# Top layers of a recommendation tower: six groups one by one, against three pairs of groups with 256 batch elements an instruction

## The chip, the cores and the metric

The kernel runs on one core of one Trainium2 chip. The metric is the device time of one execution in microseconds (us), the median of several runs. The core's engines run side by side, each with its own instruction stream, and meet at semaphores: TensorE (PE, with its weight loads shown as PEld), VectorE (DVE), ScalarE (ACT), GpSimd (POOL) and SyncE (SP), which only issues DMAs here.

## What is computed

For each of 1024 batch elements 39 embedding rows of 16 numbers are gathered. Two layers of a compressed interaction network (CIN) follow, each followed by a sum over the 16 numbers, and then three dense layers, the *top layers*.

```python
e = stack([tbl_f[ids[:, f]] for f in range(39)], axis=1)      # 1024 x 39 x 16
z = einsum('bmd,bnd->bdmn', X0, Xi).reshape(.., 39 * mi)       # twice: Xi = e, then the result
Xi = einsum('bdp,po->bod', z, W)                               # 128 outputs each time
z = concatenate([X1, X2], axis=1).sum(-1)                      # 1024 x 256
h = concatenate([z, dense_ctx], axis=1)                        # 1024 x 272
h = maximum(h @ W_top1 + b_top1, 0)                            # 512
h = maximum(h @ W_top2 + b_top2, 0)                            # 256
y = h @ W_top3                                                 # 1
```

## The kernel before

**Steps and groups.** The batch runs in 32 steps of 32 elements (`STEP`, 512 columns of element times number). Four steps make a group of 128 elements (`GROUP = 4`, `GB = 128`), so there are eight groups.

**A step.** POOL gathers the embedding rows of step s by ten indirect DMAs (L324); it may run three steps ahead (`EMBS = 3`, L320). ACT and DVE split the rows into three bf16 parts (L533, L666, L538, L671), and DVE turns them (L678). PE selects rows for the pair products with matmuls against 0/1 matrices (`pick_first`, L333, and `pick`, L338). DVE multiplies (L692), ACT and DVE split the products into high and low halves (L559, L704), and PE multiplies them by the first layer's weights (`layer1`, L357 to L366). The work of the first layer for step s is finished in step s+1: a turn of the result (`turn_x1`, L373) and products with the embeddings (`multiply_layers`, L396), whose result ACT copies (L580).

**A group.** When a group's four steps are done, PE runs its second layer (`layer2`, L412) over the next group's steps 1 to 3: 5, 6 and 2 fields in *fill* 0, 1 and 2 of each. `copy_outs` (L588, L590) then writes the group's 256 sums into `outs`, which has room for two groups side by side.

**Top layers.** One unit `u` of `TOPS` takes seven blocks (`MLP = 7`) on PE, one per call of `top_layers(u, i)`: blocks 0 to 3 make the 512 outputs of the first top layer, each with one matmul on the dense inputs (L430, in fp32r) and two in f32 (L433); blocks 4 and 5 the 256 outputs of the second, with four f32 matmuls each (L438); block 6 the last one, with two (L442). Behind each block ACT adds the bias and takes the maximum (L597, L600), or copies y (L602), and SP stores y when a unit is finished (L309).

**What sets the order.** It is written out by hand. Each step has seven places, fill 0 to fill 6, between the other work of PE; `top_block(s, i)` says by the table `TOPS` which block, if any, stands in fill i of step s. In the kernel before, unit u of 0 to 5 is group u, and all seven of its blocks stand in step 4(u+2), that is in steps 8, 12, 16, 20, 24 and 28, which have no second-layer work. Groups 6 and 7 run behind the last step. `TOP_FILLS` says which fills a step with so many blocks uses. The order of a step is: fill 0, `turn_x1`, picks 3 and 4, fill 1, the first half of `multiply_layers`, picks 5 and 6, fill 2, layer 1 of chunk 0, fill 3, the second half, layer 1 of chunks 1 and 2 with fill 4 between, `pick_first` of the next step, two picks, fill 5, layer 1 of chunks 3 and 4, fill 6, layer 1 of chunks 5 and 6.

ACT's stream follows the same fills. The copy of the next step's gathered rows (L533) stands behind fill 1's activation in it, and the copy of the first half of `multiply_layers` (L580), for which PE waits with the second half, stands behind that.

Of the kernel before, what the change touches and what calls it, by code (L numbers as in the profile page):

```python
# [28 lines left out]
GROUP = 4  # L29
GROUPS = STEPS // GROUP  # L30
GB = GROUP * STEP
# [27 lines left out]
MLP1, MLP2 = H1 // P, H2 // P  # L59
MLP = MLP1 + MLP2 + 1  # L60
# [1 line left out]
L2_STEP = sum(L2_FIELDS)  # L62


TOPS = [((g,), {GROUP * (g + 2): 7}) for g in range(GROUPS - 2)] + [((6,), {}), ((7,), {})]
TOP_FILLS = {7: range(7)}


def pair_rows():
# [67 lines left out]
def build(nc, ids, tables, dense, w0a, w0b, w1, wt1, wt1d, wt2, wt3, b1, b2, select_d, own_d, eye_d, out):  # L137
    with ExitStack() as ctx:
# [3 lines left out]
        def bank(name, *shape):  # L142
            return ctx.enter_context(nc.psum_tensor(name, [P, *shape], F32))

        def sem(name):
            return ctx.enter_context(nc.semaphore(name))
# [39 lines left out]
        z_ps = [bank(f"z_ps{i}", COLS) for i in range(ZS)]  # L186
        x1_ps = bank("x1_ps", COLS)
        l2_ps = bank("l2_ps", COLS)
# [2 lines left out]

        def top_bank(u, i):

            return l2_ps[:, 2 * GB:3 * GB] if TOPS[u][1] else z_ps[(MLP * u + i) % 2][:, 0:GB]

        def top_columns(u):

            groups = TOPS[u][0]
            at = groups[0] % 2 * GB
            return slice(at, at + len(groups) * GB), slice(groups[0] * GB, (groups[-1] + 1) * GB)  # L200
# [37 lines left out]
        mlp_done = sem("mlp_done")  # L238
# [23 lines left out]
        def top_block(s, i):  # L262

            for u, (_, steps) in enumerate(TOPS):
                if s in steps and i in TOP_FILLS[steps[s]]:
                    begin = sum(n for at, n in steps.items() if at < s)
                    return u, begin + list(TOP_FILLS[steps[s]]).index(i)
            return None

        def top_blocks_to(s):  # L270

            return sum(n for _, steps in TOPS for at, n in steps.items() if at <= s)

# [7 lines left out]
        def _(sp):  # L281
# [23 lines left out]

            for u in range(len(TOPS)):
                batch = top_columns(u)[1]
                sp.wait_ge(mlp_copied, MLP * (u + 1))
                sp.dma_start(out[batch, :].rearrange("b a -> a b"), y[0:1, batch]).then_inc(stored, 16)  # L309
            sp.wait_ge(stored, 16 * len(TOPS))  # L310

# [18 lines left out]
        def _(pe):  # L330
# [39 lines left out]
            def turn_x1(s):  # L370
                pe.wait_ge(x1_ready, s + 1)
                for g in range(BLOCKS):
                    last = nc.tensor.transpose(x1_ps[:, g * P:(g + 1) * P], x1[:, s % 2, g * P:(g + 1) * P],  # L373
                                               eye[:, :])
                last.then_inc(x1_turned, 1)
# [10 lines left out]
            def multiply_layers(s, half):  # L386
                if half == 0:
                    pe.wait_ge(x1t_ready, s + 1)
                    pe.wait_ge(xb_ready, s + 1)
                else:  # L390
                    pe.wait_ge(prod_ready, 2 * s + 1)
                for i in range(2):
                    g = 2 * half + i
                    for q in range(STRIPS):
                        r = slice(64 * q, 64 * q + 64)
                        last = nc.tensor.matmul(prod_ps[:, q, i * OWNERS * NM:(i + 1) * OWNERS * NM],  # L396
                                                x1t[r, s % 2, g, :],
                                                xb[r, s % 2, g, :, :].rearrange("p b m -> p (b m)"),
                                                start=True, stop=True)
                last.then_inc(prod_done, 1)  # L400

            def layer2(g, begin, end):
                if begin == 0:
                    if g == 0:
                        pe.wait_ge(w1_loaded, 16 * W1_LOADS)
                    pe.wait_ge(prod_ready, 2 * GROUP * (g + 1))
                    if g:
                        pe.wait_ge(outs_ready, g)
                    if top_blocks_to(GROUP * (g + 1)):
                        pe.wait_ge(mlp_copied, top_blocks_to(GROUP * (g + 1)))  # L410
                for m in range(begin, end):
                    last = nc.tensor.matmul(l2_ps[:, 0:GB], w1_sb[:, m, :], prod[:, g % 2, m, :],  # L412
                                            start=m == 0, stop=m == NF - 1)
                if end == NF:
                    last.then_inc(l2_done, 1)

            def top_layers(u, i):
                cols, batch = top_columns(u)
                bank_ps = top_bank(u, i)
                if i == 0:  # L420
                    pe.wait_ge(weights_loaded, 16 * WEIGHT_LOADS)
                    pe.wait_ge(dense_ready, 2)
                    pe.wait_ge(outs_ready, TOPS[u][0][-1] + 1)
                if TOPS[u][1]:
                    if i:
                        pe.wait_ge(mlp_copied, MLP * u + i)
                else:
                    pe.wait_ge(mlp_copied, MLP * u + i - (i not in (MLP1, MLP - 1)))
                if i < MLP1:
                    nc.tensor.matmul(bank_ps, wtd_r[:, i * P:(i + 1) * P], dense_r[:, batch], start=True, stop=False)  # L430
                    for layer in range(2):
                        at = WT1_AT + layer * H1 + i * P
                        last = nc.tensor.matmul(bank_ps, weights[:, at:at + P], outs[:, layer, cols],  # L433
                                                start=False, stop=layer == 1)
                elif i < MLP1 + MLP2:
                    for j in range(MLP1):
                        at = WT2_AT + j * H2 + (i - MLP1) * P
                        last = nc.tensor.matmul(bank_ps, weights[:, at:at + P], h1[:, j, cols],  # L438
                                                start=j == 0, stop=j == MLP1 - 1)
                else:  # L440
                    for j in range(MLP2):
                        last = nc.tensor.matmul(bank_ps[0:1, :], wt3_sb[:, j:j + 1], h2[:, j, cols],  # L442
                                                start=j == 0, stop=j == MLP2 - 1)
                last.then_inc(mlp_done, 1)
# [61 lines left out]
                    pick(s + 1, 2)  # L506
                layer1(s, 6)
            end = STEPS - 1
            top_layers(6, 0)
            turn_x1(end)  # L510
            top_layers(6, 1)
            multiply_layers(end, 0)
            top_layers(6, 2)
            multiply_layers(end, 1)
            top_layers(6, 3)
            layer2(GROUPS - 1, 0, 13)
            top_layers(6, 4)
            layer2(GROUPS - 1, 13, 26)
            top_layers(6, 5)
            layer2(GROUPS - 1, 26, NF)  # L520
            top_layers(6, 6)
            for i in range(MLP):
                top_layers(7, i)

        @block.scalar
        def _(act):
# [56 lines left out]

            def copy_outs(g):
                at = slice(g % 2 * GB, (g % 2 + 1) * GB)
                if g >= 2:
                    act.wait_ge(mlp_done, MLP * (g - 2) + MLP1)
                nc.scalar.copy(outs[:, 0, at], prod[:, g % 2, NF, :])  # L588
                act.wait_ge(l2_done, g + 1)
                nc.scalar.copy(outs[:, 1, at], l2_ps[:, 0:GB]).then_inc(outs_ready, 1)  # L590

            def end_top(u, i):
                cols, batch = top_columns(u)
                bank_ps = top_bank(u, i)
                act.wait_ge(mlp_done, MLP * u + i + 1)
                if i < MLP1:
                    last = nc.scalar.activation(h1[:, i, cols], bank_ps, ACT.Relu, bias=b1_sb[:, i:i + 1])  # L597
                elif i < MLP1 + MLP2:
                    j = i - MLP1
                    last = nc.scalar.activation(h2[:, j, cols], bank_ps, ACT.Relu, bias=b2_sb[:, j:j + 1])  # L600
                else:
                    last = nc.scalar.copy(y[0:1, batch], bank_ps[0:1, :])  # L602
                last.then_inc(mlp_copied, 1)
# [42 lines left out]
                end_fill(s, 6)  # L646
                copy_x1(s)
            end = STEPS - 1
            end_top(6, 0)
            copy_x1t(end)  # L650
            end_top(6, 1)
            copy_prod(end, 0)
            end_top(6, 2)
            copy_prod(end, 1)
            for i in range(3, MLP - 1):
                end_top(6, i)
            copy_outs(GROUPS - 1)
            end_top(6, MLP - 1)
            for i in range(MLP):
                end_top(7, i)  # L660

        @block.vector
        def _(dve):
# [146 lines left out]
```

## Time and profile before

| | us |
|---|---|
| median of 3 runs | 460.38 (459.86 to 460.52) |
| the profiled execution | 459.01 |
| its span | 457.2 |
| PE busy | 423.2 (93%) |
| DVE busy | 324.5 (71%) |
| POOL busy | 304.5 (67%) |
| ACT busy | 231.1 (51%) |

In the trace a matmul of f32 operands is two records of the same line, each with a weight load of its own; a matmul in fp32r or bf16 is one. A row of the timeline holds a start, a duration, the engine, the line and the operation; rows of the same kind that follow each other are merged and counted. Matmuls overlap with the next, so the time one takes is read from start to start. POOL's busy time leaves out the pause between one gather and the next.

### The profile page before, as it was taken

The page shows a single profiled execution, that of the slowest core. Times are in us where ns is not written, and L with a number is a line of the kernel's source. Part 1 is how long each engine was busy: PE and PEld are TensorE (multiplying, and loading weights), DVE is VectorE, ACT ScalarE, POOL GpSimd, SP SyncE. Part 2 cuts the span into 40 slices and gives each one's busy share as a digit, 9 for nine tenths or more (in the row PEclk, how much of TensorE's full clock was granted, in tenths as well). Part 3 has the DMA queues.
Part 4 walks back from the last instruction along what each step waited for, and adds up shares of the span by engine and source line. Part 5 has one row for each costly group of instructions (what it writes and reads, how often), then busy time and mean ns, then how long its engine had stood idle before and what let it go on. Part 6 is the DMA issues. An engine that isn't in the chain of part 4 may idle for free.

```text
span 457.2 us, 7147 instructions
## 1 busy us (share of the span) xinstructions
PE 423.2 (93%) x2536; PEld 287.2 (63%) x2536; DVE 324.5 (71%) x524; ACT 231.1 (51%) x460; POOL 304.5 (67%) x324
## 2 busy tenths in 40 slices
PE   4358778899999999999999999999999999999997
PEld 1025444566677666766676766666676676766796
DVE  2577878688876888688876888588877878588400
ACT  1325544455565556455565556455564556455423
POOL 5777777777777777777777777777777777730000
PEclk9768999799999999999999999999999999999999
DMA  7221222200000000000000000000000000000000
GB/s 202 64 55 31 55 55 54 53 8 6 8 7 9 8 6 6 8 8 8 8 6 8 8 6 8 7 8 8 7 8 7 8 8 6 6 5 2 0 1 2
DMA packets 17811, 8.92 MB, mean 20 GB/s; under 512 B 6568, under 2 KB 16944, under 8 KB 17776
## 3 DMA queue, kind: packets, MB, share of 16 engines
q0 software_dynamic: 10240, 2.58, 6.5%
q1 hardware_dynamic: 7536, 5.88, 4.7%
q8 instruction: 21, 0.34, 0.3%
q14 instruction: 14, 0.11, 0.1%
HBM read 8.43 MB, written 0.00 MB: 18 GB/s over the span
## 4 chain that ended last, share of the span: by engine, by line
PE 80%; POOL 12%; issue 4%; ACT 1%; DMA 1%; DVE 0%; POOLq 0%
PE l_ps L412 17%; POOL emb L324 12%; PE x_ps L366 11%; PE prod_ps L396 9%; PE x_ps L361 8%; PE z_ps L338 7%; PE x_ps L362 6%; PE x_ps L363 6%; PE x_ps L373 3%; PE l_ps L438 3%; PE prod_ps L382 2%; PE l_ps L433 2%; PE z_ps L333 2%; PE x_ps L357 1%; ACT x L565 1%
## 5 line engine op out<-in xcount | busy, mean ns | idle before, releaser
L324 POOL DMA_INDIRECT emb<-in_tables,rows_at x320 | 304.3, 951 | 99.8 <-issue 97.2
L692 DVE TENSOR_TENSOR z_ps<-z_ps,first 128x512 f32<-128x512 f32 x160 | 108.6, 697 | 69.8 <-PE z_ps L338 61.7
L704 DVE TENSOR_TENSOR low<-z_ps,high 128x512 fp32r<-128x512 f32 x128 | 87.9, 686 | 5.6 <-ACT high L559 2.4
L559 ACT CAST high<-z_ps 128x512 fp32r<-128x512 f32 x128 | 74.5, 587 | 34.3 <-DVE z_ps L692 34.0
L412 PEld LDWEIGHTS l_ps<-prod,w_sb 128*128 128x128 f32 x624 | 76.3, 191 | 22.3 <-issue 22.0
L412 PE MATMUL l_ps<-prod,w_sb 128*128 128x128 f32 x624 | 84.8, 282 | 0.0
L366 PE MATMUL x_ps<-products,ws_a 128*128 128x512 f32 x128 | 65.9, 598 | 0.0
L361 PE MATMUL x_ps<-high,ws_h 128*128 128x512 f32 x128 | 61.8, 483 | 0.0
L580 ACT COPY prod<-prod_ps 128x640 f32<-128x640 f32 x64 | 44.4, 694 | 32.5 <-PE prod_ps L396 32.5
L396 PE MATMUL prod_ps<-xb,x1t 64*128 64x160 f32 x512 | 52.4, 323 | 5.5 <-ACT prod L580 3.9
L338 PE MATMUL z_ps<-x,select 64*128 64x512 bf16 (+1 forms) x224 | 50.7, 393 | 6.2 <-DVE small L699 3.7
L362 PE MATMUL x_ps<-high,ws_l 128*128 128x512 f32 x128 | 52.3, 408 | 0.0
L363 PE MATMUL x_ps<-low,ws_h 128*128 128x512 f32 x128 | 52.3, 408 | 0.0
L396 PEld LDWEIGHTS prod_ps<-xb,x1t 64*128 64x128 f32 x512 | 36.8, 186 | 20.5 <-issue 7.7
L565 ACT COPY x<-x_ps 128x512 f32<-128x512 f32 x32 | 18.8, 587 | 49.5 <-PE x_ps L366 49.5
L692 DVE TENSOR_TENSOR products<-z_ps,first 128x512 f32<-128x512 f32 x64 | 42.6, 666 | 0.0
L545 ACT COPY first<-z_ps 128x512 f32<-128x512 f32 x32 | 18.8, 587 | 36.0 <-PE z_ps L333 36.0
L361 PEld LDWEIGHTS x_ps<-high,ws_h 128*128 128x128 f32 x128 | 24.9, 195 | 14.6 <-issue 10.5
L366 PEld LDWEIGHTS x_ps<-products,ws_a 128*128 128x128 f32 x128 | 24.2, 192 | 15.4 <-issue 12.1
L711 DVE TENSOR_TENSOR xb<-prod_ps,own 128x624 f32<-128x624 f32 x32 | 25.8, 805 | 8.7 <-PE prod_ps L382 7.1
L338 PEld LDWEIGHTS z_ps<-x,select 64*128 64x128 bf16 (+1 forms) x224 | 12.8, 94 | 30.1 <-issue 24.5
L363 PEld LDWEIGHTS x_ps<-low,ws_h 128*128 128x128 f32 x128 | 25.1, 196 | 6.2
(61 smaller groups left out, 393.2 us busy)
## 6 DMA issues: line engine op xcount, KB each, us to landing
emb<-in_tables,rows_at POOLq DMA_INDIRECT x320, 2.3
w_sb<-in_w SPq DMA_DIRECT2D x3, 640.0 KB, 4.8
weights<-in_wt SPq DMA_DIRECT2D x2, 512.0 KB, 3.9
w_sb<-in_w SPq DMA_DIRECT2D x1, 576.0 KB, 4.4
select_f<-in_select SPq DMA_DIRECT2D x1, 512.0 KB, 3.4
ws_a<-in_w0a SPq DMA_DIRECT2D x1, 448.0 KB, 4.5
ws_b<-in_w0b SPq DMA_DIRECT2D x1, 448.0 KB, 6.6
dense_f<-in_dense SPq DMA_DIRECT2D x1, 384.0 KB, 7.1
```

Of the source, the lines that this page charges most:

```text
L324: pool.indirect_dma_start(emb[0:rows, s % EMBS, j, :], None, tables, bass.IndirectOffsetOnAxis(ap=rows_at[0:rows, s, j:j + 1].bitcast(U32) ...
L338: nc.tensor.matmul(z_bank(c)[:, :], select[half, 1 + c, :], x3[half, s % 2, :], start=True, stop=True).then_inc(picked, 1)
L361: nc.tensor.matmul(x1_ps[:, :], ws_h[:, c, :], high[:, i, :], start=start, stop=False)
L362: nc.tensor.matmul(x1_ps[:, :], ws_l[:, c, :], high[:, i, :], start=False, stop=False)
L363: last = nc.tensor.matmul(x1_ps[:, :], ws_h[:, c, :], low[:, i, :], start=False, stop=stop)
L366: last = nc.tensor.matmul(x1_ps[:, :], ws_a[:, c, :], products[:, s % 2, c - FULL_AT, :], start=start, stop=stop)
L396: last = nc.tensor.matmul(prod_ps[:, q, i * OWNERS * NM:(i + 1) * OWNERS * NM], x1t[r, s % 2, g, :], xb[r, s % 2, g, :, :].rearrange("p b ...
L412: last = nc.tensor.matmul(l2_ps[:, 0:GB], w1_sb[:, m, :], prod[:, g % 2, m, :], start=m == 0, stop=m == NF - 1)
L559: nc.scalar.copy(by_batch(high[:, i % len(SPLIT), :]), product(c)).then_inc(split_high, 1)
L580: nc.scalar.copy(prod[:, g % 2, :, b:b + STEP // 2].rearrange("p m (q b) -> p m q b", q=STRIPS), prod_ps[:, :, 0:2 * OWNERS * NM].rearrang ...
L692: nc.vector.tensor_tensor(to, product(c), by_batch(first[:, s % 2, :]), ALU.mult).then_inc(made, 1)
L704: nc.vector.tensor_tensor(by_batch(low[:, i % len(SPLIT), :]), product(c), by_batch(high[:, i % len(SPLIT), :]), ALU.subtract).then_inc(sp ...
```

## The change

Only the grouping and the place of the top layers of groups 0 to 5 change. Units 0, 1 and 2 are now the pairs of groups (0, 1), (2, 3) and (4, 5), and each instruction of theirs covers 256 batch elements. The pairs' blocks stand in these places: blocks 0 to 3 of the first pair in fills 0, 1, 3 and 5 of step 12 and blocks 4 to 6 in fills 0, 1 and 3 of step 16; the second pair in the same way in steps 20 and 24; all seven blocks of the third in step 28. Step 8 holds none. Groups 6 and 7 run as before, one by one at the end, as units 3 and 4.

```diff
-TOPS = [((g,), {GROUP * (g + 2): 7}) for g in range(GROUPS - 2)] + [((6,), {}), ((7,), {})]
-TOP_FILLS = {7: range(7)}
+TOPS = [((0, 1), {12: 4, 16: 3}), ((2, 3), {20: 4, 24: 3}), ((4, 5), {28: 7}), ((6,), {}), ((7,), {})]
+TOP_FILLS = {4: (0, 1, 3, 5), 3: (0, 1, 3), 7: range(7)}
...
-            return l2_ps[:, 2 * GB:3 * GB] if TOPS[u][1] else z_ps[(MLP * u + i) % 2][:, 0:GB]
+            return l2_ps[:, 2 * GB:4 * GB] if TOPS[u][1] else z_ps[(MLP * u + i) % 2][:, 0:GB]
...
-            top_layers(6, 0)
+            top_layers(3, 0)
...
-                top_layers(7, i)
+                top_layers(4, i)
...
-                if g >= 2:
-                    act.wait_ge(mlp_done, MLP * (g - 2) + MLP1)
+                if g in (2, 4, 6):
+                    act.wait_ge(mlp_done, MLP * (g // 2 - 1) + MLP1)
...
-            end_top(6, 0)
+            end_top(3, 0)
```

PE at the turn from step 7 to step 8, before. L366 is the last layer-1 work of step 7, L430 with L433 a block of the top layers, L373 the turn of step 8:

```order
L366 MATMUL x_ps<-products,ws_a 128x512
L338 MATMUL z_ps<-x,select 128x512
L366 MATMUL x_ps<-products,ws_a 128x512
L430 MATMUL l_ps<-dense_r,wtd_r 128x128
L433 MATMUL l_ps<-outs,weights 128x128 x2
L373 MATMUL x_ps<-eye,x 128x128 x4
L338 MATMUL z_ps<-x,select 128x512 x2
L430 MATMUL l_ps<-dense_r,wtd_r 128x128
L433 MATMUL l_ps<-outs,weights 128x128 x2
L396 MATMUL prod_ps<-xb,x1t 128x160 x4
```

The same place on PE now:

```order
L366 MATMUL x_ps<-products,ws_a 128x512
L338 MATMUL z_ps<-x,select 128x512
L366 MATMUL x_ps<-products,ws_a 128x512
L373 MATMUL x_ps<-eye,x 128x128 x4
L338 MATMUL z_ps<-x,select 128x512 x2
L396 MATMUL prod_ps<-xb,x1t 128x160 x4
```

Step 8 has lost its seven blocks; the first two of them are seen here.

PE at the start of step 16 now, where the first pair's blocks 4, 5 and 6 stand (L438, L438, L442); before, this step held the seven blocks of group 2 in the form of the first piece above:

```order
L366 MATMUL x_ps<-products,ws_a 128x512
L438 MATMUL l_ps<-h,weights 128x256 x4
L373 MATMUL x_ps<-eye,x 128x128 x4
L338 MATMUL z_ps<-x,select 128x512 x2
L438 MATMUL l_ps<-h,weights 128x256 x4
L396 MATMUL prod_ps<-xb,x1t 128x160 x4
L338 MATMUL z_ps<-x,select 128x512 x2
L361 MATMUL x_ps<-high,ws_h 128x512
L362 MATMUL x_ps<-high,ws_l 128x512
L363 MATMUL x_ps<-low,ws_h 128x512
L442 MATMUL l_ps<-h,wt_sb 1x256 x2
L396 MATMUL prod_ps<-xb,x1t 128x160 x4
```

The second-layer blocks of 256 columns stand where first-layer blocks of 128 stood, and fills 2, 4, 5 and 6 of the step are empty.

## Rows read from the trace of the kernel before

**Rows 1.** The page: span and granted TensorE clock in 40 slices, in tenths.

```profile
span 457.2 us, 7147 instructions
PEclk9768999799999999999999999999999999999999
```

**Rows 2.** Waits, and POOL's timeline: the tenth gather of steps 4, 12 and 28.

```profile
POOL emb L324 <- issue: 97.2, 319, 0.3
65.38 0.91 POOL L324 DMA_INDIRECT emb<-in_tables,rows_at  x1 [0.30 <-issue]
165.62 0.92 POOL L324 DMA_INDIRECT emb<-in_tables,rows_at  x1 [0.30 <-issue]
366.02 0.91 POOL L324 DMA_INDIRECT emb<-in_tables,rows_at  x1 [0.30 <-issue]
```

**Rows 3.** Timeline, PE and ACT: the end of step 3 and step 4.

```profile
61.80 1.02 PE L366 MATMUL x_ps<-products,ws_a 128*128 128x512 f32 x2
63.50 0.66 PE L373 MATMUL x_ps<-eye,x 128*128 128x128 f32 x4 [0.68 <-ACT x L565]
67.76 0.46 ACT L533 CAST parts<-emb 128x160 bf16<-128x160 f32 x1 [1.93 <-DMA emb<-in_tables,rows_at]
68.86 0.81 PE L396 MATMUL prod_ps<-xb,x1t 64*128 64x160 f32 x8 [1.49 <-ACT prod L580]
71.15 0.38 PE L333 MATMUL z_ps<-x,select 128*128 128x512 bf16 x1
```

**Rows 4.** Timeline, PE: `pick_first` of steps 8, 12 and 28.

```profile
122.77 0.39 PE L333 MATMUL z_ps<-x,select 128*128 128x512 bf16 x1
173.87 0.39 PE L333 MATMUL z_ps<-x,select 128*128 128x512 bf16 x1
378.24 0.39 PE L333 MATMUL z_ps<-x,select 128*128 128x512 bf16 x1
```

**Rows 5.** Timeline, PE: step 8, around fills 0, 1, 2, 5 and 6.

```profile
124.92 1.02 PE L366 MATMUL x_ps<-products,ws_a 128*128 128x512 f32 x2
125.78 0.38 PE L338 MATMUL z_ps<-x,select 128*128 128x512 bf16 x1
125.99 1.02 PE L366 MATMUL x_ps<-products,ws_a 128*128 128x512 f32 x2
127.69 0.66 PE L373 MATMUL x_ps<-eye,x 128*128 128x128 f32 x4
...
128.59 0.33 PE L430 MATMUL l_ps<-dense_r,wtd_r 96*128 96x128 f32 x1
128.76 0.66 PE L433 MATMUL l_ps<-outs,weights 128*128 128x128 f32 x4
129.35 0.81 PE L396 MATMUL prod_ps<-xb,x1t 64*128 64x160 f32 x8
...
130.60 0.33 PE L430 MATMUL l_ps<-dense_r,wtd_r 96*128 96x128 f32 x1
...
131.18 0.48 PE L361 MATMUL x_ps<-high,ws_h 128*128 128x512 f32 x1
...
136.47 1.16 PE L438 MATMUL l_ps<-h,weights 128*128 128x128 f32 x8
137.39 0.48 PE L361 MATMUL x_ps<-high,ws_h 128*128 128x512 f32 x1
...
138.97 0.60 PE L442 MATMUL l_ps<-h,wt_sb 128*1 128x128 f32 x4
139.50 1.12 PE L366 MATMUL x_ps<-products,ws_a 128*128 128x512 f32 x2
```

**Rows 6.** Timeline, PE: the second layer of the last group, 13 fields.

```profile
437.93 3.17 PE L412 MATMUL l_ps<-prod,w_sb 128*128 128x128 f32 x26
440.93 1.06 PE L438 MATMUL z_ps<-h,weights 128*128 128x128 f32 x8
```

**Rows 7.** Windows: us, busy time of PE, PEld, DVE, ACT, POOL, then granted clock.

```profile
82.00:88.00 6.00, 6.00 (x18) 3.63 (x17) 4.50 (x8) 2.42 (x4) 4.48 (x6) 0.50 0.37 90
```

More of the change, by code:

```diff
@@ L508, in _ @@
             end = STEPS - 1
-            top_layers(6, 0)
+            top_layers(3, 0)
             turn_x1(end)
-            top_layers(6, 1)
+            top_layers(3, 1)
             multiply_layers(end, 0)
-            top_layers(6, 2)
+            top_layers(3, 2)
             multiply_layers(end, 1)
-            top_layers(6, 3)
+            top_layers(3, 3)
             layer2(GROUPS - 1, 0, 13)
-            top_layers(6, 4)
+            top_layers(3, 4)
             layer2(GROUPS - 1, 13, 26)
-            top_layers(6, 5)
+            top_layers(3, 5)
             layer2(GROUPS - 1, 26, NF)
-            top_layers(6, 6)
+            top_layers(3, 6)
             for i in range(MLP):
-                top_layers(7, i)
+                top_layers(4, i)
         @block.scalar
@@ L648, in _ @@
             end = STEPS - 1
-            end_top(6, 0)
+            end_top(3, 0)
             copy_x1t(end)
-            end_top(6, 1)
+            end_top(3, 1)
             copy_prod(end, 0)
-            end_top(6, 2)
+            end_top(3, 2)
             copy_prod(end, 1)
             for i in range(3, MLP - 1):
-                end_top(6, i)
+                end_top(3, i)
             copy_outs(GROUPS - 1)
-            end_top(6, MLP - 1)
+            end_top(3, MLP - 1)
             for i in range(MLP):
-                end_top(7, i)
+                end_top(4, i)
         @block.vector
```

## The prediction

> **What bounds the kernel now.** I read the list of waits first, then the timeline, POOL against PE. POOL shows one kind of idle time only, 0.3 us of issue between gathers; it never waits for another engine, so its pace is its own. The tenth gather of step 12 ends at 166.54 and that of step 28 at 366.93 [rows 2]: 200.39 us for 16 steps, 12.52 us a step. PE begins the first pick of step 12 at 173.87 and that of step 28 at 378.24 [rows 4]: 204.37 us for the same steps, 12.77 a step or 51.1 a group. PE is the bound there, but by a quarter of a microsecond a step, and all the slack that POOL gains comes from that.
>
> At the start POOL is the bound. In step 4 the tenth gather ends at 66.29, the copy of the gathered rows on ACT starts at 67.76 when the DMA has landed, and the next first pick at 71.15 [rows 2, 3]. So the earliest a first pick can start is the end of the last gather plus 1.47 plus 3.39, which I call the floor. PE meanwhile stands still for 1.49 us in one place, because the copy of its first products waits behind that ACT copy.
>
> How far PE is behind the floor decides what removed work is worth. Step 12: the floor is 166.54 + 4.86 = 171.4. In the last step of a group ACT has `copy_outs` in the same chain, and I add 0.1: 171.5. The pick is at 173.87, so PE is 2.4 behind. Step 28: the floor is 366.93 + 4.86 + 0.1 = 371.9, the pick at 378.24, so PE is 6.3 behind. A gain up to step 12 cannot exceed 2.4 us, and up to step 28 it cannot exceed 6.3.
>
> **Step 8 loses its seven blocks.** What each costs, start to start in rows 5: block 0 in fill 0 costs nothing. From the last L366 to the turn it is 125.99 to 127.69, 1.70 us, and in step 4, with no block, it is 61.80 to 63.50, also 1.70 [rows 3, 5], since the turn waits for ACT's copy. Block 1 takes 0.76 (128.59 to 129.35), block 2 takes 0.58 (130.60 to 131.18), block 3, like block 1 ahead of an L396, about 0.7. Block 5 takes 0.92 (136.47 to 137.39), and I take 0.9 for blocks 4 and 5. Block 6 takes 0.53 up to the next matmul (138.97 to 139.50), some 0.65 with the pause ahead of it. Without block 1 PE would wait for the turned copy for about half of that time, so the step sheds about 4.1 us. From the pick of step 8 at 122.77 PE alone would come to step 12 at 122.77 + 51.1 - 4.1 = 169.8. The floor says 171.5. So of 4.1 us removed only **2.4 us** is gained, and 1.7 us becomes waiting for gathers, 0.4 us or so in each of steps 8 to 11. That cover (DVE's chain, the gathers) isn't mine to move: POOL's stream is unchanged. The bounds of this term are 2.0 (the landing or the chain is 0.4 slower) and 2.5.
>
> **What a wide block costs.** The trace has no f32 matmul of 256 columns. The nearest rows are on either side. At 512 columns an f32 matmul, two records, takes 0.86 (124.92 to 125.78) [rows 5]. At 128 columns 26 records take 3.00 us (437.93 to 440.93) [rows 6], 0.115 a record or 0.23 a matmul, where a quarter of 0.86 would be 0.215. So time follows columns with only a few per cent on top, and 256 columns take 0.43. The gain of the pairing is therefore not in the streaming: it is in the pauses around a block, which now come once for two groups. Block 2 shows it: 0.58, of which 2 x 0.215 is the two f32 matmuls, the rest is L430 and the change-over. I keep the pause, and add 0.43 for the two matmuls and 0.05 for L430.
>
> The Trainium skill, "TensorE: Matmul & The Clock Gate", section "Back-to-back issue gap", gives for streams of weight load and matmul about 81 ns at 128 columns and 131 ns at 512, so that by an estimate between its figures a matmul twice as wide would cost a fifth more, not twice as much. The trace's 0.23 and 0.86 us for f32 speak against it here; what it would give is the second rival.
>
> **Steps 12 and 16 (and 20 and 24), against before.** Step 12: fill 0 now holds 0.06 + 0.11 + 0.85 = 1.02 us against the 0.84 that is waited for ACT's copy anyway (1.70 less the 0.86 of L366), +0.18. Fills 1 and 3 hold wide blocks in place of narrow ones, +0.48 each. Fill 5 holds a wide first-layer block of 1.06 in place of a narrow second-layer one of 0.9, +0.16. Fills 2, 4 and 6 are emptied, -0.58 - 0.9 - 0.65. Sum -0.83. Step 16: block 4 in fill 0 is four matmuls, 1.76 against 0.84, +0.92; block 5 in fill 1 is 1.71 + 0.17 of change-over against 0.76, +1.12; block 6 in fill 3 about +0.37; fills 2, 4, 5, 6 emptied, -0.58 - 0.9 - 0.9 - 0.65. Sum -0.62. A pair of groups saves 1.45 us, the two pairs **2.9 us**. Bounds per pair: 0.8 (half of the pauses grow with the block) and 2.0 (the pauses vanish behind longer matmuls). Together with 2.4 this is 5.3 ahead at the first pick of step 28, within the 6.3 that the floor allows there; at 2.0 a pair it would be 6.4 and just be cut. Within a pair the lead is uneven, but by the same sums it stays above the floor at steps 13 to 16 by some tenths.
>
> **Step 28** holds a whole pair: fill 0 +0.18, fills 1 to 3 +0.48 each, fills 4 and 5 +0.86 each, fill 6 +0.43: **+3.8 us** (bounds 3.3 and 4.4). Nothing hides it: PE is 5 us ahead of before, but the gathers are by then far ahead of PE, and steps 29 to 31 and the tail are PE's.
>
> **What rides on the other queues.** ACT has 21 activations of twice the width instead of 42. The activations stand ahead of the copies for which PE waits (L571, L580), but in each of these places PE is in its longer block or its turn at that time; I cost them at nothing, and at up to 0.1 us a block if that cover fails. `copy_outs` of groups 2, 4 and 6 waits for block 3 of the pair before, which stands three steps ahead, and queues nothing. SP stores three times where it stored six, all before the tail. The tail's two groups are the same instructions in the other of two banks, free long before: nothing.
>
> **Sum.** -2.4 - 2.9 + 3.8 = -1.5 or -1.6, on the profiled execution's 459.01 (span 457.2): 457.4. The median of the runs is 1.4 above that execution, so the forecast for it is **458.8 us**.
>
> **The rivals.**
> *The clock falls in step 8.* With its fills empty the step looks like step 4, after which PE ran 82 to 88 at 0.50, that is 1.2 GHz [rows 1, 7], behind a pause at the same L396. Six microseconds at half clock lose about 3 us, and the waiting of 1.7 us in steps 8 to 11 takes part of it, which leaves a loss of 1.3: 460.1. For it: it happened once. Against: steps 1 to 4 had such pauses for longer, and in step 8 PE arrives late, so the long pause at L396 should shrink to tenths. Chance 0.14.
> *A wide matmul is limited by its weight load, not by its columns.* With a 128-column matmul taking 0.23 and a 256-column one 0.28, the 18 f32 matmuls of a pair take 5.0 in place of 8.3 us. A pair saves 3.3, the lead at step 28 is cut at 6.3 by the gathers, and step 28 costs only 0.9 more: 460.38 - 5.4 = 455.0. The section named above would have it so. The 0.86 us at 512 columns speaks against. Chance 0.03.
> *Slower: the pauses grow with the block.* If a wide block costs all of two narrow ones (ACT's wider activation holds up L571 and L580, so each change-over doubles too), a pair in two steps saves 0.5 and step 28 costs 4.9 more: -2.4 - 1.0 + 4.9 = +1.5, 461.9. The work shed in step 8 is then mostly waiting, and the work put into step 28 is all PE's. Going evenly from the forecast to this, it decides at half: when the pauses of about 0.1 to 0.2 us a block are kept at 1.5 times. Nothing in rows 5 shows a pause that depends on width. Chance 0.11.
>
> **How the numbers follow.** The forecast has 0.72. A gain is told from no change above 0.2%, 0.9 us. The forecast's terms span a gain of 0.6 to 2.9, so 0.62 of its 0.72 lies beyond 0.9 and 0.10 within. Faster: 0.62 + 0.03 = 0.65. Same: 0.10 + 0.14 = 0.24. Slower: 0.11. The range reaches from 457.3 (the best ends of the terms) to 461.0, over the clock's case and the near part of the slower one; it leaves out about 0.15.
>
> **What the profile after would show.** The first pick of step 12 at 171.5, with ACT waiting for the gather's DMA in steps 8 to 11 and POOL's rows where they were. The first pick of step 28 at about 373. L438 on 256 columns at 0.21 us a record. Step 28 longer than its own before by 3.8. If the first pick of step 12 comes later than 172.5 the first term is wrong, by the clock if a window near 130 shows less than 1.0. If the distance from step 12 to step 28 has not shrunk by about 2.9 the pauses were misjudged. If it is 200.4, POOL has become the bound throughout.

## The result: 457.06 us, and the profile after

| | before | after |
|---|---|---|
| median | 460.12 (10 runs) | 457.06 (10 runs, 455.36 to 458.71) |
| ratio | | 0.9928, 95% interval 0.9907 to 0.9948 |
| profiled execution, span | 459.01, 457.2 | 455.83, 454.0 |
| PE busy | 423.2 | 417.9 |
| ACT busy | 231.1 | 226.7 |

The change makes the kernel 3.1 us faster, by the medians, where 1.6 was forecast. The time is 0.24 us below the range, and the kernel before, from which the forecast counted, came out 0.26 lower over ten runs than over the three on record (460.12 and 460.38).

The page of the changed kernel: its span, the chain that ended last by engine, and the granted clock (as in [rows 1]); then two of its waits.

```profile
span 454.0 us, 6859 instructions
POOL 62%; issue 20%; PE 15%; DMA 1%; ACT 1%; DVE 0%; POOLq 0%
PEclk9758998999999999999999999999999999999999
```

```profile
POOL emb L324 <- issue: 97.2, 319, 0.3
ACT parts L533 <- DMA emb<-in_tables,rows_at: 32.5, 27, 4.3
```

The chain has changed hands. Before, it was 80% TensorE and 12% gathers; now it is 62% gathers and 15% TensorE. GpSimd itself does the same as before [rows 2]. What is new is that ScalarE waits for the landing of a gather 27 times, up to the end. Before there were 6 such waits, all at the start.

The timeline of the changed kernel: `pick_first` of steps 12 and 28 on TensorE, against [rows 4]; the tenth gathers of the same steps, against [rows 2]; and ScalarE's copy of gathered rows for steps 12, 24 and 28.

```profile
171.49 0.38 PE L333 MATMUL z_ps<-x,select 128*128 128x512 bf16 x1 [0.41 <-DVE x L678]
371.51 0.38 PE L333 MATMUL z_ps<-x,select 128*128 128x512 bf16 x1
165.26 0.92 POOL L324 DMA_INDIRECT emb<-in_tables,rows_at  x1 [0.30 <-issue]
365.37 0.92 POOL L324 DMA_INDIRECT emb<-in_tables,rows_at  x1 [0.30 <-issue]
167.65 0.47 ACT L533 CAST parts<-emb 128x160 bf16<-128x160 f32 x1 [1.83 <-DMA emb<-in_tables,rows_at]
317.56 0.47 ACT L533 CAST parts<-emb 128x160 bf16<-128x160 f32 x1 [1.21 <-DMA emb<-in_tables,rows_at]
367.75 0.47 ACT L533 CAST parts<-emb 128x160 bf16<-128x160 f32 x1 [1.05 <-DMA emb<-in_tables,rows_at]
```

Step 12 is 173.87 - 171.49 = 2.4 us earlier, as forecast, with the gathers of this execution 0.4 us early. Step 28 is 378.24 - 371.51 = 6.7 us earlier, where 5.3 was forecast. Its tenth gather is 366.02 - 365.37 = 0.65 us earlier too, so 6.1 of the 6.7 is the change's, and in the same way 2.0 of the 2.4 at step 12. That is the floor, 6.3 and 2.4 by the prediction: the pairs have saved enough to put TensorE back on the pace of the gathers. From the start of step 12 to that of step 28 it takes 200.0 us, GpSimd's time. By the first pick of step 31 the lead is down to 3.2 us (417.18 before, 414.00 after), and it ends at that: step 28 gave 3.5 back.

### The profile page after: what moved, and what is told of

It is laid out like the page before. It is cut to its first block, busy times and chain, and to the rows that moved or that the text cites. A ratio compares the mean times of both kernels' runs of the same rounds, so it can differ in the third digit from the quotient of the medians.

```text
span 454.0 us, 6859 instructions
## 1 busy us (share of the span) xinstructions
PE 417.9 (92%) x2416; PEld 278.9 (61%) x2416; DVE 325.2 (72%) x524; ACT 226.7 (50%) x439; POOL 303.7 (67%) x324
## 3 DMA queue, kind: packets, MB, share of 16 engines
q0 software_dynamic: 10240, 2.58, 6.4%
## 4 chain that ended last, share of the span: by engine, by line
POOL 62%; issue 20%; PE 15%; DMA 1%; ACT 1%; DVE 0%; POOLq 0%
POOL emb L324 62%; PE l_ps L412 4%; PE x_ps L366 2%; PE prod_ps L396 2%; PE x_ps L361 1%; PE z_ps L438 1%; PE l_ps L438 1%; PE x_ps L363 1%; PE x_ps L362 1%; PE z_ps L338 1%; PE z_ps L433 1%; DMA emb<-in_tables,rows_at 0%; PE x_ps L373 0%; DMA idx<-in_ids 0%; PE prod_ps L382 0%
## 5 line engine op out<-in xcount | busy, mean ns | idle before, releaser
L366 PE MATMUL x_ps<-products,ws_a 128*128 128x512 f32 x128 | 65.7, 596 | 0.0
L396 PE MATMUL prod_ps<-xb,x1t 64*128 64x160 f32 x512 | 52.6, 325 | 6.6 <-ACT prod L580 4.6
L396 PEld LDWEIGHTS prod_ps<-xb,x1t 64*128 64x128 f32 x512 | 37.0, 187 | 24.7 <-ACT prod L580 10.9
L565 ACT COPY x<-x_ps 128x512 f32<-128x512 f32 x32 | 18.8, 587 | 46.5 <-PE x_ps L366 46.5
L366 PEld LDWEIGHTS x_ps<-products,ws_a 128*128 128x128 f32 x128 | 24.5, 192 | 14.9 <-issue 11.2
L533 ACT CAST parts<-emb 128x160 bf16<-128x160 f32 x32 | 15.0, 467 | 32.5 <-DMA emb<-in_tables,rows_at 32.5
L338 PEld LDWEIGHTS z_ps<-x,select 64*128 64x128 bf16 (+1 forms) x224 | 12.7, 94 | 29.2 <-issue 22.7
```

What stands on the lines that cost most here:

```text
L338: nc.tensor.matmul(z_bank(c)[:, :], select[half, 1 + c, :], x3[half, s % 2, :], start=True, stop=True).then_inc(picked, 1)
L366: last = nc.tensor.matmul(x1_ps[:, :], ws_a[:, c, :], products[:, s % 2, c - FULL_AT, :], start=start, stop=stop)
```

## The experiments

**The whole saving of TensorE, without the gathers in the way.** Two kernels leave out one of the ten gathers of a step (the fields of that slot stay zero), once from the kernel before and once from the changed one:

```diff
-                for j in range(SLOTS):
-                    rows = P if j < SLOTS - 1 else P - 32
+                for j in range(SLOTS - 1):
+                    rows = P
...
```

ScalarE's count of landed gathers and the clearing of the empty slot follow this.

> The kernel before with nine gathers a step in place of ten (the last ten fields of each quarter's slot 9 stay zero, so y is that of fewer fields). GpSimd then needs about 11.3 us a step, less than TensorE's 12.1 to 14.7, from step 5 on. Both theories: the start is shorter by about 1.25 us for each of the first five steps and the rest is TensorE's, so about 453 us, 6 to 8 below the kernel before. It is the base for the next runs.

> The changed kernel with the same nine gathers a step. Theory A (the gathers cut the lead in both halves; without them the whole of TensorE's saving shows): step 8 sheds 3.8 us, each pair that is laid over two steps saves 2.5, step 28 costs 3.55 more, so 5.2 us (4.7 to 5.8) below light_before. Rival B (the sizes of the prediction: 4.1 and 1.45 a pair, 3.8 more in step 28): 3.2 us below light_before.

Measured: 452.44 and 448.25 us, 4.2 apart. Chance at the start makes the totals coarse: from 30 to 40 us the granted clock was 0.98 in the one profile and 0.59 in the other, and up to 80 us it fell again in both, so that the changed one is already 2.4 us late at step 8. From then on both are bound by TensorE, and a step's time can be read from one ScalarE copy of x (L565) to the next, to a few hundredths. First the timeline of the light kernel before, the copies of steps 7, 8, 11, 12, 27 and 28:

```profile
120.35 0.59 ACT L565 COPY x<-x_ps 128x512 f32<-128x512 f32 x1 [1.25 <-PE x_ps L366]
135.04 0.59 ACT L565 COPY x<-x_ps 128x512 f32<-128x512 f32 x1 [1.88 <-PE x_ps L366]
...
171.45 0.59 ACT L565 COPY x<-x_ps 128x512 f32<-128x512 f32 x1 [1.25 <-PE x_ps L366]
186.14 0.59 ACT L565 COPY x<-x_ps 128x512 f32<-128x512 f32 x1 [1.88 <-PE x_ps L366]
...
375.83 0.59 ACT L565 COPY x<-x_ps 128x512 f32<-128x512 f32 x1 [1.25 <-PE x_ps L366]
390.51 0.59 ACT L565 COPY x<-x_ps 128x512 f32<-128x512 f32 x1 [1.88 <-PE x_ps L366]
```

The same of the light changed kernel, with steps 15 and 16:

```profile
122.72 0.58 ACT L565 COPY x<-x_ps 128x512 f32<-128x512 f32 x1 [1.25 <-PE x_ps L366]
134.18 0.58 ACT L565 COPY x<-x_ps 128x512 f32<-128x512 f32 x1 [1.25 <-PE x_ps L366]
...
170.60 0.58 ACT L565 COPY x<-x_ps 128x512 f32<-128x512 f32 x1 [1.25 <-PE x_ps L366]
183.76 0.58 ACT L565 COPY x<-x_ps 128x512 f32<-128x512 f32 x1 [1.89 <-PE x_ps L366]
...
220.21 0.59 ACT L565 COPY x<-x_ps 128x512 f32<-128x512 f32 x1 [1.25 <-PE x_ps L366]
233.85 0.58 ACT L565 COPY x<-x_ps 128x512 f32<-128x512 f32 x1 [1.25 <-PE x_ps L366]
...
369.94 0.58 ACT L565 COPY x<-x_ps 128x512 f32<-128x512 f32 x1 [1.25 <-PE x_ps L366]
387.91 0.58 ACT L565 COPY x<-x_ps 128x512 f32<-128x512 f32 x1 [1.77 <-PE x_ps L366]
```

So a step with seven narrow blocks takes 14.69 us, an empty one 11.46, one with four wide blocks 13.16, with three 13.64, and with seven 17.97. A pair saves 2 x 14.69 - 13.16 - 13.64 = 2.58 us. The prediction had 1.45, theory A 2.5. Step 8 sheds 3.23 (4.1 predicted) and step 28 costs 3.28 more (3.76). The sum is -3.23 - 2 x 2.58 + 3.28 = -5.1 us. With all ten gathers only 3.1 of the 5.1 reach the end.

The same copies of x in the first profile of the changed kernel show where the rest goes. Steps 8 to 11 take 50.12 us there and 47.88 in the light one: 2.2 us of waiting for gathers, of which 1.4 is a better start that it had over the kernel before (its copy of step 7 at 125.63, before 127.05) and 0.8 is the change's. Steps 12 to 27 take 0.7 longer than in the light kernel (200.02 against 199.34) and step 28 takes 0.3 longer (18.25 against 17.97). Of 5.1 us 1.8 are lost in this way, and 3.3 are left.

**The same work, seven blocks in one step.** An edit of one line:

```diff
-TOPS = [((0, 1), {12: 4, 16: 3}), ((2, 3), {20: 4, 24: 3}), ((4, 5), {28: 7}), ((6,), {}), ((7,), {})]
+TOPS = [((0, 1), {12: 7}), ((2, 3), {20: 7}), ((4, 5), {28: 7}), ((6,), {}), ((7,), {})]
```

> The changed kernel with each pair's seven blocks in one step: the first pair in step 12, the second in 20, the third in 28; steps 8, 16 and 24 are empty. The number of instructions and their width are those of the changed kernel. Theory A (what a pair saves is mostly waiting that its blocks cover in two steps instead of one): first pick of step 12 at -2.4 against before, then +3.55, -3.8, +3.55, -3.8, +3.55, so about +0.6 us against the kernel before (-0.5 to +1.5). Rival (the saving lies in the width of the instructions, wherever they stand): the same time as the changed kernel, 3.1 us below before.

Measured: 461.33 us, ratio 1.0033 (1.0011 to 1.0055), 0.8 us slower than before by the medians and, by the ratios to before, 4.8 slower than the changed kernel, with the same instructions. The rival falls: the width alone saves nothing. A wide seven takes 6.51 more than an empty step, and two narrow sevens 2 x 3.23 = 6.46.

Why shows in an emptied step. Step 16 of this kernel on TensorE, against [rows 3] and [rows 5]:

```profile
230.75 0.66 PE L373 MATMUL x_ps<-eye,x 128*128 128x128 f32 x4 [0.68 <-ACT x L565]
...
232.08 0.81 PE L396 MATMUL prod_ps<-xb,x1t 64*128 64x160 f32 x8 [0.35 <-ACT x1t L571]
233.34 0.61 PE L338 MATMUL z_ps<-x,select 64*128 64x512 bf16 x2 [0.44 <-DVE small L699]
```

Three waits, for ScalarE's two copies and for VectorE, 1.47 us together, and they come back whenever nothing stands in fills 0 and 1. The windows of the same kernel (us, busy times, granted clock as the third number from the end) show a second price:

```profile
230.00:234.00 4.00, 2.53 (x18) 1.34 (x17) 2.69 (x5) 3.16 (x7) 3.08 (x4) 0.92 0.06 6
234.00:236.00 2.00, 2.00 (x7) 1.25 (x9) 2.00 (x4) 0.86 (x3) 1.63 (x2) 0.50 0.11 16
```

Behind these waits the clock fell to 0.50, that is 1.2 GHz, and this empty step took 12.49 us in place of 11.46. It is the first rival of the prediction, in another place. In the empty step 24 of the same execution the same three waits passed with the clock at full speed, in 11.45 us.

**Narrow blocks in the new places.** The light changed kernel with groups 1, 3 and 5 left out of the early top layers, so that each block is 128 wide where a wide one stood:

```diff
-TOPS = [((0, 1), {12: 4, 16: 3}), ((2, 3), {20: 4, 24: 3}), ((4, 5), {28: 7}), ((6,), {}), ((7,), {})]
+TOPS = [((0,), {12: 4, 16: 3}), ((2,), {20: 4, 24: 3}), ((4,), {28: 7}), ((6,), {}), ((7,), {})]
...
```

The width of the bank and the wait in `copy_outs` follow the table.

> light_after with only groups 0, 2 and 4 in its three early units (groups 1, 3 and 5 are not computed), so every block is 128 wide and stands where the wide one stood. An emptied step was worth 3.23 us for seven narrow blocks in one step, a pair of wide halves in two steps 3.94. Theory A (the places save more than the width: in fills 0 and 1 a block covers a wait, and it has two steps' worth of them): a narrow unit in two steps costs 1.8 to 2.3, so that two of them would cost about the 3.94 of one wide pair, and the kernel is 3.5 us below light_after within the two pairs, plus 3.3 in step 28, 6.8 in all. Rival (the width saves, the places don't): a narrow unit in two steps costs its 3.23, and the kernel is 1.4 plus 3.3, 4.7 us below light_after.

Measured: 437.69 us, 10.6 below the light changed kernel. The two profiles are 12.7 apart at step 31, 3.1 of it by chance at the start and 9.7 from step 8 on. Both expected numbers, 6.8 and 4.7, were too small, the rival's by more. Its copies of x behind steps 11, 12, 15 and 16:

```profile
167.55 0.58 ACT L565 COPY x<-x_ps 128x512 f32<-128x512 f32 x1 [1.25 <-PE x_ps L366]
179.63 0.59 ACT L565 COPY x<-x_ps 128x512 f32<-128x512 f32 x1 [1.81 <-PE x_ps L366]
...
216.06 0.58 ACT L565 COPY x<-x_ps 128x512 f32<-128x512 f32 x1 [1.25 <-PE x_ps L366]
227.60 0.58 ACT L565 COPY x<-x_ps 128x512 f32<-128x512 f32 x1 [1.25 <-PE x_ps L366]
```

Four narrow blocks make a step 12.08 us long and three make it 11.54, against 11.46 empty. A group's seven blocks over two steps cost 0.70, in one step 3.23. So a step swallows some 2 us of top-layer work in its waits, whatever its width, and only the rest is paid for. That is an estimate: with the 0.84 us that block 0 has in fill 0 the fills of [rows 5] add up to 5.3 us for a narrow unit, and 3.23 of them show. By it the wide form takes about 2 us of work a pair away (two narrow units show 6.46 and hide twice 2; the wide one shows 6.51 and hides 2 once), and laying it over two steps keeps both steps' cover in use. The waits of an empty step add up to about as much: in step 8 of the light changed kernel they are the three of above (0.68, 0.35 and 0.44 us) and a fourth one, for the rows that VectorE turns, 1.90 us together.

```profile
129.91 0.38 PE L333 MATMUL z_ps<-x,select 128*128 128x512 bf16 x1 [0.43 <-DVE x L678]
```

**Where in a step a block stands.** The light changed kernel with the block of fill 1 moved to fill 2 in steps 12, 16, 20 and 24:

```diff
-TOP_FILLS = {4: (0, 1, 3, 5), 3: (0, 1, 3), 7: range(7)}
+TOP_FILLS = {4: (0, 2, 3, 5), 3: (0, 2, 3), 7: range(7)}
```

> light_after with the blocks of fill 1 of steps 12, 16, 20 and 24 in fill 2 instead, the work being the same. Theory A (a block in fill 1 stands where TensorE would wait for two copies and for VectorE, 0.3 ahead of the first half of multiply_layers and 0.6 behind it, so that most of a wide block's time is free there): 0.9 us a step slower than light_after, 3 to 3.6 in all. Rival (a block costs its own time wherever it stands): no difference to light_after.

Measured: 450.90 us against 448.25 in the same rounds. The medians, 2.7 apart, are under the 3 to 3.6 expected; the profiles show why. The profiled execution of this kernel had the better start: at the first pick of step 12 it is 2.8 us ahead of the light changed kernel, and from step 25 on 1.1 behind it. That is 3.9 us lost in four steps, 1.05 each in steps 12 and 20 and 0.87 each in 16 and 24, a little over what was expected. Step 12 by its copies of x, 14.20 in place of 13.16, and on TensorE the wait for ScalarE that has come back in fill 1:

```profile
167.82 0.58 ACT L565 COPY x<-x_ps 128x512 f32<-128x512 f32 x1 [1.25 <-PE x_ps L366]
182.02 0.58 ACT L565 COPY x<-x_ps 128x512 f32<-128x512 f32 x1 [1.89 <-PE x_ps L366]
170.30 0.81 PE L396 MATMUL prod_ps<-xb,x1t 64*128 64x160 f32 x8 [0.77 <-ACT x1t L571]
```

By the rows of step 12 in the two kernels fill 1 gives back only 0.34 us when its block of 1.2 us is gone, and 0.20 of that is lost again behind the products that follow, so in fill 1 the wide block is all but free. In fill 2 it costs 0.99, and fill 3 takes 0.2 longer. The rival, that the place doesn't matter, falls. The edit moves ScalarE's activation with the block.

**The cap of the gathers alone.** The kernel before without the top layers of groups 0 and 1:

```diff
-TOPS = [((g,), {GROUP * (g + 2): 7}) for g in range(GROUPS - 2)] + [((6,), {}), ((7,), {})]
+TOPS = [((g,), {GROUP * (g + 2): 7}) for g in range(2, GROUPS - 2)] + [((6,), {}), ((7,), {})]
...
```

The numbers of the last two units and the wait in `copy_outs` follow the table.

> The kernel before without the top layers of groups 0 and 1 (their 256 outputs are not computed), so steps 8 and 12 are empty. Theory A (the gathers cut the lead): the first pick of step 12 is 2.4 to 2.8 us earlier than before and that of step 16 3.5 to 4, where ScalarE waits for the gather's DMA; all later steps are TensorE's, so the kernel is 3.5 to 4 us shorter than before. Rival (removed TensorE work is worth its own time): light_after showed 3.2 us for an emptied step, so 6.4 us.

Measured: 457.26 us, ratio 0.9948 (0.9927 to 0.9969), 2.5 us less than before for 6.5 us of work removed. The rival falls, and theory A's number is too high by one. Against before the first pick of step 16 is 2.8 us earlier, with its gather 0.7 later, so 3.5 as expected. But step 16 holds seven narrow blocks, and ScalarE's activation for the third of them stands behind its copy of the next rows. There the lead is cut once more, to 1.8: the copy waits for the gather, and the fourth block on TensorE for that activation.

```profile
230.87 0.47 ACT L533 CAST parts<-emb 128x160 bf16<-128x160 f32 x1 [1.18 <-DMA emb<-in_tables,rows_at]
232.34 0.30 PE L430 MATMUL l_ps<-dense_r,wtd_r 96*128 96x128 f32 x1 [0.84 <-ACT h L598]
```

A filled step can be stopped by a gather while TensorE still has most of its blocks before it. The floor of the prediction (gather plus 4.86) is that of an empty step.

**The third pair undone.** Groups 2 and 3 as a pair in step 20, groups 4 and 5 alone in steps 24 and 28:

```diff
-TOPS = [((0, 1), {12: 4, 16: 3}), ((2, 3), {20: 4, 24: 3}), ((4, 5), {28: 7}), ((6,), {}), ((7,), {})]
+TOPS = [((0, 1), {12: 4, 16: 3}), ((2, 3), {20: 7}), ((4,), {24: 7}), ((5,), {28: 7}), ((6,), {}), ((7,), {})]
...
```

The width of the bank, the numbers of the last two units and the wait in `copy_outs` follow the table.

> The changed kernel with the third pair undone: groups 2 and 3 as one pair with seven blocks in step 20, group 4 alone in step 24, group 5 alone in step 28, the first pair as in the change. Theory A: against before, -2.4 at step 12, -2.5 for the pair in two steps, +3.3 for the wide seven in step 20, nothing for the narrow ones, so 1.3 to 1.9 us below before. Rival (step 28's wide blocks are what keeps the change from its full gain, since the lead of 6.3 stands until there): with narrow blocks in step 28 the kernel keeps 5 to 6 us.

Measured: 459.17 us, ratio 0.9985 (0.9973 to 0.9997), 0.6 us below before, less than half of the 1.3 to 1.9 expected. In the profile the lead at the first pick of step 20 is 3.6, where 4.9 was expected; the gathers of this execution are 1.0 late there, and they cap it. From step 22 on it is 0.0: the wide seven took all of it. The rival is out: narrow blocks in step 28 do not keep the lead, since step 20 has spent it. In these runs only a pair that lies over two steps gains.

**A third pair over two steps as well.** Its blocks 4 to 6 go behind the last step, where they cover the same three waits; group 6 follows, and the last second layer is cut into four pieces (the stream of ScalarE in the same order):

```diff
-TOPS = [((0, 1), {12: 4, 16: 3}), ((2, 3), {20: 4, 24: 3}), ((4, 5), {28: 7}), ((6,), {}), ((7,), {})]
+TOPS = [((0, 1), {12: 4, 16: 3}), ((2, 3), {20: 4, 24: 3}), ((4, 5), {28: 4, 32: 3}), ((6,), {}), ((7,), {})]
...
+            pe.wait_ge(outs_ready, GROUPS - 1)
+            top_layers(2, 4)
+            turn_x1(end)
+            top_layers(2, 5)
+            multiply_layers(end, 0)
+            top_layers(2, 6)
+            multiply_layers(end, 1)
             top_layers(3, 0)
-            turn_x1(end)
             top_layers(3, 1)
-            multiply_layers(end, 0)
-            top_layers(3, 2)
-            multiply_layers(end, 1)
-            top_layers(3, 3)
-            layer2(GROUPS - 1, 0, 13)
-            top_layers(3, 4)
-            layer2(GROUPS - 1, 13, 26)
-            top_layers(3, 5)
-            layer2(GROUPS - 1, 26, NF)
+            for i, at in enumerate(range(0, NF, 10)):
+                layer2(GROUPS - 1, at, min(at + 10, NF))
+                top_layers(3, i + 2)
             top_layers(3, 6)
...
```

> The changed kernel with the third pair over two steps too: blocks 0 to 3 in fills 0, 1, 3 and 5 of step 28, blocks 4 to 6 behind the last step, where they cover the waits for the turn and for the two halves of multiply_layers; group 6 follows them, with the last second layer cut into four pieces. All outputs are computed. Theory A (a wide unit over two such places is 2.5 us cheaper than in one): step 28 costs 1.5 less than before in place of 3.3 more, of which the gathers hide part (the lead may not pass about 7.5), the end costs 3 to 4 more, so 1 us (0.3 to 2) below the changed kernel, about 456. Rival (the end is bound by its own chain of small matmuls and activations and work added there costs its full 4.5): the same as the changed kernel or 0.5 slower.

Measured: 455.41 us, ratio 0.9905 (0.9881 to 0.9928). As the chips and rounds differed, this kernel and the changed one then ran together, with a version whose last second layer is cut at 9, 18, 27 and 36 fields:

> The changed kernel once more, on the same chip and in the same rounds as the next two, so that they can be compared: 3.0 us below before, as in its first runs.

> late_pair once more, beside the changed kernel on one chip. If the 1.6 us between their medians in different runs is the kernel's, 1 to 1.8 us below after_again; if it was the chip's, within 0.5.

> late_pair with the last second layer cut at 9, 18, 27 and 36 fields, so that its last three fields stand between block 5 and block 6 of group 6. In late_pair TensorE waits 0.46 us there for the activation of block 5, and its last three fields would take 0.7. Theory: 0.3 to 0.5 us below late_pair. Rival (the copy of the last group's sums sets the end, whatever stands ahead of it): the same.

Measured, beside a kernel before of 459.39:

| | us | ratio to before | 95% interval |
|---|---|---|---|
| changed kernel | 456.80 | 0.9928 | 0.9900 to 0.9957 |
| late_pair | 456.09 | 0.9915 | 0.9887 to 0.9943 |
| late_pair2 | 455.28 | 0.9899 | 0.9868 to 0.9929 |

The order is the expected one, with late_pair only 0.7 below the changed kernel where 1 to 1.8 was expected, and late_pair2 0.8 below late_pair where 0.3 to 0.5 was. The intervals overlap, so 0.7 and 0.8 us are what these runs point to and not settled. The profiles show the exchange. The first profile of late_pair is 1.5 us behind the changed kernel's at the first pick of step 12, since one gather landed late: ScalarE could copy its rows only 2.96 us after GpSimd's end (166.26 to 169.22), where it took 1.47 in the changed kernel (166.18 to 167.65). It is 0.8 behind at step 28; at step 31 it is 4.2 ahead, and its end, with three more wide blocks, takes 4.1 longer. The late landing, and the wait that late_pair2 was to fill, in late_pair:

```profile
169.22 0.46 ACT L533 CAST parts<-emb 128x160 bf16<-128x160 f32 x1 [3.38 <-DMA emb<-in_tables,rows_at]
443.88 1.06 PE L438 MATMUL z_ps<-h,weights 128*128 128x128 f32 x8
445.40 0.60 PE L442 MATMUL z_ps<-h,wt_sb 128*1 128x128 f32 x4 [0.46 <-ACT h L600]
```

In late_pair2 the wait is gone, with the last three fields in its place:

```profile
444.56 1.06 PE L438 MATMUL z_ps<-h,weights 128*128 128x128 f32 x8
445.45 0.83 PE L412 MATMUL l_ps<-prod,w_sb 128*128 128x128 f32 x6
446.22 0.60 PE L442 MATMUL z_ps<-h,wt_sb 128*1 128x128 f32 x4
```

**A poor start, by chance.** The second profile of the changed kernel has a span of 457.4 where the first had 454.0. Its window from 85 to 90 us:

```profile
85.00:90.00 5.00, 5.00 (x17) 2.77 (x16) 3.21 (x7) 1.28 (x2) 3.78 (x5) 0.50 0.45 102
```

TensorE ran at 1.2 GHz there, and the first pick of step 7 is 6.2 us later than in the first profile. At step 28 it is 3.7 later, its gathers 1.7 later, and 3.4 at the end. So nearly half of a loss at the start is made good from the same slack that eats a gain, and two executions of one kernel differ by 3.4 us.

This execution also shows what the first one didn't. ScalarE waits for the landing of a gather only six times in it, the last at 83 us, so from there on the gathers cut nothing: how much of TensorE's saving they take depends on how the start went. And behind the waits of the empty step 8 the clock fell, in its windows from 134 us:

```profile
134.00:136.00 2.00, 1.57 (x5) 0.96 (x5) 1.94 (x5) 1.64 (x4) 1.39 (x3) 0.60 0.05 9
136.00:138.00 2.00, 2.00 (x11) 1.15 (x9) 1.97 (x5) 0.33 (x1) 1.50 (x2) 0.55 0.10 8
```

The waits are those of step 16 of the kernel with sevens (0.68, 0.35 and 0.44 us), and the step took 12.47 us in place of 11.46.

## Why the prediction was wrong, and where it was right

**What bounds the kernel: right.** GpSimd's pace and the two caps of 2.4 and 6.3 are borne out within 0.4 us: 2.0 at step 12 and 6.1 at step 28, both taken at equal gathers. At these two steps, where ScalarE has `copy_outs` as well, the floor is the gather plus 5.3 (171.49 - 166.18) and 5.2 (371.51 - 366.29), not the 4.96 assumed. It holds for steps without blocks behind ScalarE's copy, which is where the caps were taken; the run without groups 0 and 1 shows that a filled step is stopped with less of a lead. And the caps bind only in an execution with a good start: in the second profile TensorE was 2.6 us (step 12) and 2.0 us (step 28) further behind its gathers than in the first.

**Step 8 loses its seven blocks: right in what reaches step 12, not in what is shed.** 3.23 us are shed and not 4.1. In the emptied step TensorE waits for VectorE in two places that the prediction left out, 0.44 us behind the first half of `multiply_layers` and 0.43 ahead of `pick_first`. The excess was waiting either way, so the cap hid this error: that the term came out as forecast is in part luck.

**Steps 12 and 16: the step that failed.** The prediction had 0.83 + 0.62 = 1.45 us a pair; measured are 14.69 - 13.16 = 1.53 and 14.69 - 13.64 = 1.05, together 2.58. The sign was right and the term was too small, and its main source was named wrong in part. The prediction put the gain into the pauses that come once for two groups; the kernel with sevens has these too and saves nothing. What pays is that a pair over two steps covers the waits of both, and of that the prediction counted only fill 0. Fill by fill: block 1 and the picks behind the first half of `multiply_layers` in step 8 before (the start of that half, 129.35, is in [rows 5]) and in the changed kernel's step 12:

```profile
130.28 0.39 PE L338 MATMUL z_ps<-x,select 64*128 64x512 bf16 x2
...
177.38 0.38 PE L430 MATMUL l_ps<-dense_r,wtd_r 96*128 96x256 f32 x1
...
178.56 0.81 PE L396 MATMUL prod_ps<-xb,x1t 64*128 64x160 f32 x8
179.21 0.38 PE L338 MATMUL z_ps<-x,select 64*128 64x512 bf16 x2
```

Block 1 takes 1.18 against 0.76, +0.42, as assumed within 0.06. But the picks behind L396 start 0.65 after it, where they started 0.93 after it before (129.35 to 130.28): 0.28 us of waiting, inside no block, that the longer block covers, in step 12 and in step 16. An empty step names the wait there, for VectorE (L699). The prediction weighed only the fills themselves. This is 0.56 of the 1.13 that was missed. Of the rest, 0.12 is fill 3 of step 12, where the light kernels show the wide block at 1.08 us against 0.72 for the narrow one, +0.36 and not +0.48; what remains is spread in pieces below 0.1. The emptied fills shed what was forecast, within 0.1 each. Blocks 4 and 5 at 256 columns went as forecast, here block 4 in fill 0 of step 16:

```profile
225.34 1.89 PE L438 MATMUL l_ps<-h,weights 128*128 128x256 f32 x8
227.07 0.60 PE L373 MATMUL x_ps<-eye,x 128*128 128x128 f32 x4
```

1.73 us (227.07 - 225.34) for four matmuls, 0.43 each.

**The bounds of that term were too narrow.** The best case of a pair was put at 2.0, and the true one lies beyond it. The two pairs then save 5.2, which with 2.4 is 7.6, cut at the 6.3 that the prediction itself named. With the right sizes its own floor would have given -6.3 + 3.3 = -3.0, or 457.4. That lies inside the range, and so does the measured gain of 3.06 when it is counted from 460.38, the median that the forecast started from. The 0.24 by which the time lies outside is no more than the 0.26 by which that median came down over ten runs; the size of the term was wrong all the same. The "gain of 0.6 to 2.9" from which the chances were taken does not follow from the bounds: at their worst ends the terms add up to -2.0 - 1.6 + 4.4 = +0.8.

**Step 28: right, a little high.** 3.8 forecast; 3.3 measured in the light kernels and 3.6 in the changed one (18.25 against 14.68). Nothing hid it. But the gathers were not far ahead of TensorE by then, as the prediction had it: ScalarE's copies wait for their landing there too, and TensorE's fourth block of step 28 waits for an activation behind such a copy, which is most of the 0.3 between the two numbers:

```profile
381.73 0.35 PE L430 MATMUL l_ps<-dense_r,wtd_r 96*128 96x256 f32 x1 [0.24 <-ACT h L597]
```

**The rivals.** The clock stayed at full speed in the changed kernel's step 8 in the first profile and fell there in the second, at a cost of 1.0 us and not of 3, as it did in step 16 of the kernel with sevens. So the first rival did come true in some executions, and how many of the ten runs it touched is not known. The wide matmul follows its columns (0.43 us), so the estimate made between the figures of the Trainium skill, "TensorE: Matmul & The Clock Gate", section "Back-to-back issue gap", is not what these f32 matmuls take; the measurement decides. The third rival's premise, that a wide unit costs all of two narrow ones, holds for seven blocks in one step (6.51 against 6.46), but its prices do not: a pair over two steps saves 2.58 and not 0.5, and step 28 costs 3.3 more and not 4.9.

## What to carry to other kernels

An instruction stream with waits in fixed places can swallow some other work in each step, here about 2 us by the estimate above. Work that is spread over the steps, in the places just ahead of the waits, is nearly free up to that, and the same work in one step pays for all beyond it, while the emptied step pays its waits again. When a second engine has a pace of its own only a few tenths of a microsecond a step better than the first, compute how far the first is behind it at each point: that distance, and not the work removed, is the most that an edit can gain there. And when work leaves a fill, look at the waits between the fills too, not at the fill alone.

## What was not expected of the hardware

The same seven blocks cost 3.23 us in one step and 0.70 in two. Doubling an f32 matmul's columns from 128 to 256 nearly doubled its time (0.23 us, against 0.43), so that the wider form saved little but change-overs. And behind three waits of TensorE, of 0.68, 0.35 and 0.44 us, the granted clock fell to 0.50 for about 3 us in two executions (step 16 of the kernel with sevens, step 8 in the second profile of the changed kernel), while six other empty steps in these runs, of 11.45 to 11.46 us each, passed at full clock. No run shows what decides between the two.
